# A decoder layer on one core: a new order of shared blocks and routed tiles, and joined turns

**Profile.** The page is one execution under the profiler, slowest core; times in us unless marked ns, Lnnn a source line. Parts: engine busy times, 40 slices in busy tenths (PEclk is TensorE's granted clock), DMA queues, the critical chain, the costliest instruction groups (busy, mean ns, idle before and its releaser), DMA issues.

```text
span 749.3 us, 14812 instructions
## 1 busy us (share of the span) xinstructions
PE 608.1 (81%) x5639; PEld 450.4 (60%) x5639; DVE 469.2 (63%) x1061; ACT 302.9 (40%) x698; POOL 248.6 (33%) x314
## 2 busy tenths in 40 slices
PE   7898778787877788889878779869987788449992
PEld 6444554357666567446756558526866568348891
DVE  6987878787545557868745546778744554633532
ACT  5844431243255544313344545323344555223540
POOL 7762336184111105445210014526201112541014
PEclk9999999798999989979999999999998999968996
DMA  8942000010211100311021100122011110221312
GB/s 208 314 146 64 2 2 1 1 58 15 57 50 56 37 30 22 87 41 44 22 71 51 49 30 15 51 68 68 15 36 50 50 37 15 71 80 44 113 47 84
DMA packets 44470, 43.15 MB, mean 58 GB/s; under 512 B 9769, under 2 KB 41842, under 8 KB 44402
## 3 DMA queue, kind: packets, MB, share of 16 engines
q1 hardware_dynamic: 39426, 31.98, 14.6%
q0 software_dynamic: 3072, 8.39, 3.5%
q10 hardware_dynamic: 1904, 1.84, 0.7%
HBM read 26.07 MB, written 16.12 MB: 56 GB/s over the span
## 4 chain that ended last, share of the span: by engine, by line
PE 50%; DVE 26%; POOL 7%; ACT 7%; issue 6%; DMA 1%; POOLq 0%; DVEq 0%
DVE nm L1957 5%; DVE A L1875 4%; PE bank L1187 3%; PE bank L1395 3%; PE bank L1191 3%; PE bank L1302 2%; PE bank L1406 2%; PE bank L1270 2%; PE bank L1192 2%; PE bank L1193 2%; PE bank L1272 2%; PE bank L1271 2%; PE bank L1479 2%; PE bank L1525 2%; POOL xs_rows L724 2%
## 5 line engine op out<-in xcount | busy, mean ns | idle before, releaser
L808 POOL TENSOR_SCALAR_AFFINE_SELECT A<-A 128x512 f32<-128x512 f32 x56 | 34.0, 640 | 255.3 <-ACT A L1068 255.2
L1875 DVE TENSOR_TENSOR A<-bank,decay 128x512 f32<-128x512 f32 x128 | 77.9, 679 | 7.5 <-PE bank L1395 7.3
L712 POOL TENSOR_TENSOR hT<-hb,hT 128x256 fp32r<-128x256 f32 (+1 forms) x48 | 35.1, 732 | 100.8 <-ACT hT L911 100.7
L1298 PE MATMUL bank<-wD,hT 128*128 x60 | 23.1, 385 | 43.7 <-DVE hT L1796 43.7
L1790 DVE TENSOR_TENSOR xTf<-bank,xTf 128x256 fp32r<-128x256 f32 x60 | 25.3, 421 | 50.9 <-ACT xTf L922 50.9
L1191 PE MATMUL bank<-xTf,wH 128*128 128x256 f32 x176 | 56.2, 319 | 0.6 <-ACT A L941 0.6
L1819 DVE TENSOR_TENSOR hb<-hb,bank 128x256 f32<-128x256 f32 (+1 forms) x48 | 20.1, 419 | 55.3 <-ACT hb L918 55.1
L1187 PE MATMUL bank<-A,wA 128*128 128x512 f32 x96 | 48.4, 647 | 7.5 <-DVE A L1730 6.9
L1395 PE MATMUL bank<-rbdV,A 32*128 32x512 f32 x256 | 47.0, 701 | 9.0 <-DVE A L1875 4.3
L1192 PE MATMUL bank<-xTf,wH 128*128 128x256 f32 x176 | 52.7, 299 | 0.0
L1193 PE MATMUL bank<-xTf,wL 128*128 128x256 f32 x176 | 52.6, 299 | 0.0
(11 more groups left out here) (262 smaller groups left out, 1676.6 us busy)
## 6 DMA issues: line engine op xcount, KB each, us to landing
A<-xs_rows SPq DMA_DIRECT2D x60, 128.0 KB, 2.1
ys_rows<-A SPq DMA_DIRECT2D x60, 128.0 KB, 1.7
A<-in_x SPq DMA_DIRECT2D x4, 512.0 KB, 4.1
res<-in_x SPq DMA_DIRECT2D x4, 512.0 KB, 4.7
out_x<-res SPq DMA_DIRECT2D x8, 256.0 KB, 2.2
xs_rows<-hb SPq DMA_DIRECT2D x1, 1920.0 KB, 14.1
rawW<-in_L_ffn_w_gate SPq DMA_DIRECT2D x2, 704.0 KB, 6.4
rawW<-in_L_ffn_w_up SPq DMA_DIRECT2D x2, 704.0 KB, 6.9
```

Of the source, the lines that this page charges most:

```text
L1298: mm(o, h2[:, 0, 0:P], wDf[:, bass.ds(e * C + DH * C, C)], start=True, stop=False, skip_group_check=True)
L1875: tt(att[:, (u % 2) * 4 + i, :].rearrange("p (j t) -> p j t", j=4), PS[SCORE_BANKS[(4 * u + i) % 7]][:, :].rearrange("p (j t) -> p j t", j=4),
```

**Timings so far.**

| what | value |
|---|---|
| three runs | 752.52, 758.68, 758.82 us |
| median | 758.68 us |
| the profiled execution's own time | 751.06 us |
| its span | 749.3 us |
| TensorE, matmuls (PE) | 608.1 us busy, 81% |
| VectorE (DVE) | 469.2 us, 63% |
| ScalarE (ACT) | 302.9 us, 40% |
| GpSimd (POOL) | 248.6 us, 33% |

**Computes.**

```python
x = x + attn(layernorm(x))                     # decay attention, 32 heads of 8
x = x + xattn(layernorm(x), ctx)               # 16 heads of 16, causal softmax
h = layernorm(x)
shared = (silu(h @ sw_gate) * (h @ sw_up)) @ sw_down
top_w, top_i = top_k(softmax(h @ router_w.T), 2)           # weights then scaled to sum 1
routed = sum over the two experts e of top_w * ((silu(h @ w_gate[e]) * (h @ w_up[e])) @ w_down[e])
out = x + routed + sigmoid(h @ shared_gate_w) * shared
```

**Patch.** The order of items becomes an explicit list: in the first three groups six shared blocks, three routed tiles, then four times one shared block and three routed tiles, then two shared blocks; in the last group nine shared blocks, all routed tiles, three shared blocks. Each batch of the woven part then has one tick at point a, two at b and one at c (before: one, one, two); the key scores stand between b and c. The turns (transposes) of tile r+1 and of the hidden rows of tile r-1 share one PSUM bank, one ScalarE copy and one VectorE subtraction. Products that had 48, 64 or 96 rows have 128, with zeroed weight rows. In the tail two shared blocks stand ahead of the ranking, the mixing of the group before stands behind the token placing, and VectorE instead of GpSimd makes the low halves of shared blocks.

```diff
-    TAIL_AHEAD = SFB
+    TAIL_AHEAD = 9
+        WOVEN = shared(*range(SFB)) + routed(0, 1, 2)
+        for b in range(GB):
+            WOVEN += shared(SFB + b) + routed(*range(3 * b + 3, 3 * b + 6))
+        WOVEN += shared(SFB + GB, SFB + GB + 1)
+        LAST = shared(*range(TAIL_AHEAD)) + routed(*range(RT)) + shared(*range(TAIL_AHEAD, FN))
+        ITEMS = [WOVEN] * (NG - 1) + [LAST]
...
+        def turns_in(f):
+            first = item(f, "r", 0)
+            at = {}
...
+            else:
+                at[first - 1] = [("x", 0)]
+                for r in range(RT + 1):
+                    at[item(f, "r", r) if r < RT else item(f, "r", RT - 1) + 1] = [("x", r + 1)] * (r + 1 < RT) + [("h", r - 1)] * (r > 0)
+            return at
...
+        def down_tick(f, kind, i):
+            at = item(f, kind, i)
+            if kind == "s" or late(f):
+                return at + 2
+            return item(f, "r", i + 1) if i + 1 < RT else at + 1
...
-        COUNT = dict(n0=1, n1=2, n2=2, n3=2, n4=1, n5=1, y0=2, r0=1, r1=1, r2=1)
+        COUNT = dict(n0=1, n1=2, n2=2, n3=1, n4=1, n5=2, y0=1, r0=1, r1=1, r2=1)
         for b in range(GB):
-            for p, k in (("a", 1), ("b", 1), ("c", 2)):
+            for p, k in (("a", 1), ("b", 2), ("c", 1)):
                 COUNT[f"x{b}{p}"] = k
...
             def ffn_tick(f, n):
-                if high_late(f, n):
-                    low_part(f, shared_at(f, n - 1))
-                if high_now(f, n):
-                    low_part(f, shared_at(f, n))
-                if n >= TICKS - 4:
-                    gather(f, 2 * (n - TICKS + 4))
-                    gather(f, 2 * (n - TICKS + 4) + 1)
+                if not late(f):
+                    for m in (high_late(f, n), high_now(f, n)):
+                        if m is not None:
+                            low_part(f, m)
+                if n >= TICKS - 2:
+                    for q in range(4):
+                        gather(f, 4 * (n - TICKS + 2) + q)
...
+            def turned_high(f, n):
+                act.wait_ge(turned, turns_by(f, n))
...
+                act.activation(split_units(f, n, 0), split_source(f, n), ACT.Copy).then_inc(t_hi, 1)
...
-                mm(o, h2[0:I2, 0, P:2 * P], wDf[0:I2, bass.ds(e * C + DM * C, C)], start=False, stop=False, skip_group_check=True)
-                mm(o, h2[0:I1, 1, P:2 * P], wDf[0:I1, bass.ds(e * C + DM * C, C)], start=False, stop=True,
+                mm(o, h2[:, 0, P:2 * P], wDf[:, bass.ds(e * C + DM * C, C)], start=False, stop=False, skip_group_check=True)
+                mm(o, h2[:, 1, P:2 * P], wDf[:, bass.ds(e * C + DM * C, C)], start=False, stop=True,
                    skip_group_check=True).then_inc(down_done, 1)
...
             for n in range(TICKS):
+                if n == 2:
+                    rank_tokens(NG - 1)
                 ffn_tick(NG - 1, n)
...
+            def turned_low(f, n):
+                dve.wait_ge(t_hi, turns_by(f, n))
+                tt(split_units(f, n, 1), split_source(f, n), split_units(f, n, 0).bitcast(F32), ALU.subtract).then_inc(t_lo, 1)
...
+                if late(g):
+                    ffn_tick(g, 0)
+                    ffn_tick(g, 1)
+                    copy_rank(g)
+                    place_tokens(g)
+                    for n in range(2, 5):
+                        ffn_tick(g, n)
...
-                if g:
+                if late(g):
+                    routed_out(g - 1, 0)
+                    ffn_tick(g, 5)
+                    routed_out(g - 1, 1)
+                elif g:
                     copy_rank(g)
+                    routed_out(g - 1, 0)
+                    routed_out(g - 1, 1)
```

More of the change, by code:

```diff
@@ L131, in decoder_layer @@
         xm = A[:, R2 + 1032:R2 + 3080].rearrange("p (s n) -> p s n", s=4)
-        yg = [A[:, R2 + 3080 + q * C:R2 + 3080 + (q + 1) * C] for q in range(3)] + [rk[:]] + [ring[:, q, :] for q in range(4)]
+        yg = [A[:, R2 + 3080 + q * C:R2 + 3080 + (q + 1) * C] for q in range(4)] + [ring[:, q, :] for q in range(4)]
         att = A[:, R2:R2 + 4096].rearrange("p (s n) -> p s n", s=8)
@@ L449, in down_lag, with shared, routed @@
-        def down_lag(f):
-            return 1 if f + 1 < NG else 2
+        def shared(*ms):
+            return [("s", m) for m in ms]
+        def routed(*rs):
+            return [("r", r) for r in rs]
+        WOVEN = shared(*range(SFB)) + routed(0, 1, 2)
[3 more added lines that the diff above has]
+        LAST = shared(*range(TAIL_AHEAD)) + routed(*range(RT)) + shared(*range(TAIL_AHEAD, FN))
@@ new lines, in decoder_layer, with item, item_at, late @@
+        ITEMS = [WOVEN] * (NG - 1) + [LAST]
+        assert all(len(items) == NI for items in ITEMS)
+        def item(f, kind, i):
+            return ITEMS[f].index((kind, i))
+        def item_at(f, n, kind):
+            return ITEMS[f][n][1] if 0 <= n < NI and ITEMS[f][n][0] == kind else None
+        def late(f):
+            return f + 1 == NG
+        def turns_in(f):
+            first = item(f, "r", 0)
+            at = {}
+            if late(f):
+                at[first - 1] = [("x", 0), ("x", 1)]
+                for r in range(RT + 1):
+                    at[item(f, "r", r) if r < RT else item(f, "r", RT - 1) + 1] = [("x", r + 2)] * (r + 2 < RT) + [("h", r - 1)] * (r > 0)
+            else:
+                at[first - 1] = [("x", 0)]
+                for r in range(RT + 1):
+                    at[item(f, "r", r) if r < RT else item(f, "r", RT - 1) + 1] = [("x", r + 1)] * (r + 1 < RT) + [("h", r - 1)] * (r > 0)
+            return at
@@ new lines, in decoder_layer, with turns_by, turn_of, turn_bank @@
+        TURNS = [turns_in(f) for f in range(NG)]
+        TURN_BASE = [sum(len(t) for t in TURNS[:f]) for f in range(NG)]
+        def turns_by(f, n):
+            return TURN_BASE[f] + sum(at <= n for at in TURNS[f])
+        def turn_of(f, kind, r):
+            return next(turns_by(f, n) for n in TURNS[f] if (kind, r) in TURNS[f][n])
+        def turn_bank(f, n):
+            return 3 + turns_by(f, n) % 2 if late(f) else 4
+        def hidden_slot(f, kind, i):
+            if kind == "s":
+                return i % 2 if i < SFB or late(f) else 0 if i == FN - 1 else 1
+            return i % 2 if late(f) else 0
@@ new lines, in split_units, with split_source @@
+        def split_units(f, n, z):
+            at = [z * 2 + r % 2 if kind == "x" else 8 + 2 * hidden_slot(f, "r", r) + z for kind, r in TURNS[f][n]]
+            return units[:, at[0]:at[-1] + 1:max(1, at[-1] - at[0]), :]
+        def split_source(f, n):
+            w = len(TURNS[f][n])
+            return PS[turn_bank(f, n)][:, 0:w * HT].rearrange("p (w t) -> p w t", w=w)
+        def down_tick(f, kind, i):
[3 more added lines that the diff above has]
+            return item(f, "r", i + 1) if i + 1 < RT else at + 1
@@ new lines, in downs_at, with downs_to, slot_freed @@
+        def downs_at(f, n):
+            return [("r", r) for r in range(RT) if down_tick(f, "r", r) == n] + [("s", m) for m in range(FN) if down_tick(f, "s", m) == n]
+        DOWNS = [sum((downs_at(f, n) for n in range(TICKS)), []) for f in range(NG)]
+        assert all(len(d) == NI for d in DOWNS)
+        def downs_to(f, kind, i):
+            return f * NI + DOWNS[f].index((kind, i)) + 1
+        def slot_freed(f, kind, i):
+            slot = hidden_slot(f, kind, i)
+            for k, j in reversed(DOWNS[f][:DOWNS[f].index((kind, i))]):
+                if hidden_slot(f, k, j) == slot:
+                    return downs_to(f, k, j)
+            for k, j in reversed(DOWNS[f - 1]) if f else ():
+                if hidden_slot(f - 1, k, j) == slot:
+                    return downs_to(f - 1, k, j)
+            return 0
@@ L453, in loads_before, with y_ahead, shared_bank, low_made @@
+        def y_bank(f, r):
+            return 0 if late(f) else 5 + (f * NI + down_tick(f, "r", r) + 1) % 2
+        def y_ahead(f, n):
+            done = [r for kind, r in downs_at(f, n - 1) if kind == "r"]
+            return done[0] if done and not late(f) else None
+        def shared_bank(f, half):
+            return 2 if late(f) and half else 7
+        def low_made(f, m):
+            return (s_lo_end, m + 1) if late(f) else (s_lo, f * FN + m + 1)
         def loads_before(f, r):
@@ L491, in high_late @@
         def high_late(f, n):
-            return n >= 1 and shared_at(f, n - 1) is not None and n - 1 not in AT_END
+            return item_at(f, n - 1, "s") if n - 1 not in AT_END or late(f) else None
         def high_now(f, n):
-            return shared_at(f, n) is not None and n in AT_END
+            return item_at(f, n, "s") if n in AT_END and not late(f) else None
         HIGH_AT = dict(n1=(3, 4), n2=(5, 6))
@@ L552, in ffn_tick @@
                     load_tile(f, 1)
[L553 to L558, removed]
+                for kind, r in TURNS[f].get(n, ()):
+                    if kind == "x" and r + 2 < RT:
+                        load_tile(f, r + 2)
```

(167 more changed lines are left out.)

186 lines of the change are left out of this document (61 added, 125 removed).

**Estimate beforehand.** The tail was taken as bound by a chain, not a busy engine, the woven part as having TensorE busy about eight tenths. 758.7 us less 15 (tail) less 7 (woven part) gives 737 us, range 723 to 751.

**Effect.** Run time went down by 3.7%.

| what | before | after |
|---|---|---|
| median, us | 755.6 | 727.25 (726.96 to 728.17) |
| profiled execution, us | 751.06 | 728.17 |
| its span, us | 749.3 | 726.4 |
| TensorE busy, us | 608.1 | 584.6 |
| VectorE busy, us | 469.2 | 472.0 |

The median of before takes in one run made beside the changed kernel. The ratio of the times is 0.963, with a 95% interval from 0.957 to 0.968: the changed kernel is faster by 3.7%, or 28.3 us between the medians. The two profiled executions lie 22.9 us apart, as that of before was shorter than each of the four runs behind its median.

A forecast was written before the change was run, and what follows sets the result against it.

The forecast's parts named there:

- The forecast of 737 us: Whole kernel: 758.7 us less 15 in the tail less 7 in the woven part; faster by over 1%: 0.81.
- the 22 us of the sum: Whole kernel: the forecast gains together, 15 us from the tail and 7 us from the woven part.
- The products on 128 rows keep their columns and change nothing.: Products filled up to 128 rows: their columns stay the same, so no time is gained or lost.
- The tail, 15 us forecast: Behind the last router: scatters some 5 us earlier, routed tiles some 10, gathers within 3 us of the last tile, not 8.
- The woven part, 7 us forecast from half of a 43.7 us wait: Routed down product's wait on the subtracted hidden half: half would be 21 us, wider copies and the pair give most back.
- both waits of a batch: Woven part: 24 waits of 1.8 us, two per batch, fitting two tiles that queue on ScalarE behind the exponentials.
- The slow side, one tile that no longer covers exponentials and selects: Woven part: TensorE waits 3 us more in each of twelve batches, 36 us, giving 780 us; slower: 0.07.

**Why the prediction was right in its size and wrong in two steps.**

The measured cause first. Two parts of the change made the kernel faster: the full 128 rows, and the order of the tail. With the old row counts put back alone the changed kernel took 746.4 instead of 727.3 us, 19.1 us more; with the tail's order put back alone it took 741.6 us, 14.4 us more. The new order of the woven part and the joined turns brought nothing: without the full rows the woven part took 533.2 us, 13.0 more than the 520.2 us before, and TensorE stood still there for 96.8 us instead of 84.8. With the full rows it took 517.0 us in the new order, and 514.5 in the old one. That fits the sum of the two parts, 33.5 us, which is more than the 28.3 us between the medians. The full rows and the new tail over the old woven order were not run.

- **The forecast of 737 us, in a range from 723 to 751.** The time, 727.25 us, lies inside. Between the two profiled executions the gain was 22.9 us, close to the 22 us of the sum; between the medians it was 28.3. The sum started from 758.7 us, while later runs of the kernel before had medians of 752.6 and 753.0. It came out by luck in part: the tail gave 7 us more than forecast, the woven part 4 us less, and what the woven part gave came from a term that the forecast had put at nothing.

- **"The products on 128 rows keep their columns and change nothing."** This step failed. Columns are not all: the 48-row product of each routed tile started 0.21 us behind its neighbour, and the next product 0.31 us behind it, where 0.12 is usual. A tile in the tail took 2.35 us before and 2.00 after. With the old row counts put back it took 2.38 us. With 96 rows for both short products the whole took 724.5 us, and products of 64 rows followed each other at 0.12 us, so a short count itself was not the price; the change to 48 rows and back was. The Trainium skill says in "TensorEngine Tiling (Array Packing)", Key Properties, that a change of the tiling mode drains TensorE; its list of configurations, in Available Configurations, has rows of 128, 64 and 32. The traces agree as far as they go: 96 rows behind 128 cost no time, and 48 rows cost it on both sides (0.21 and 0.31 us). That the 48 rows ran in another mode is not shown. Packed shared blocks had 64 rows and were filled, too; their share of the 19.1 us was not measured apart. In the kernel before, the full rows alone gave 738.6 against 753.0 us, 14.4 us, about half of the whole gain.

- **The tail, 15 us forecast.** It became 22.2 us shorter. The mechanism held: shared blocks fill the time in which TensorE had waited 9.0 us for the choice of experts and 7.6 us for a low half that GpSimd made only behind its scatters. Scatters came 3.7 us earlier (5 were forecast), the first routed down product 10.4 (10), and the gathers started 2.4 us behind the last tile's down product instead of 8.2 us (3 and 8). The term left out is the 5.0 us by which the run of routed tiles became shorter, which is the rows again. With the old order of the tail the tail took 109.3 us instead of 91.0; with only its start put back 101.2 us.

- **TensorE's clock in the tail.** It was granted 0.84, 0.70 and 0.83 of full speed in the three stretches of 10 us from 660 us on, behind a wait of 9 us; in the changed kernel it was granted 1.00 in each of the same three stretches, where none of its waits was over 1.0 us; its own slow stretch lay earlier, 0.50 from 643 to 648 us, behind a wait of 3.3 us. Before, the products of the shared blocks began 0.21 us apart for the first 4 us behind that wait, at the level of 1.2 GHz, and 0.12 us apart later, at 2.4 GHz. The prediction had no term for this; it lies within the tail's gain, and its share was not measured apart.

- **The woven part, 7 us forecast from half of a 43.7 us wait.** This step failed, too. The woven part fell by 3.2 us, and not in this way: TensorE's busy time fell by 14.4 us, and it stood still for 11.2 us more. The prediction put both waits of a batch behind the exponentials. Only one stood there: TensorE waited 1.75 us at 413.94 us for a half that ScalarE turned to only behind four exponentials of 2.07 us together. The other, 2.17 us at 424.81 us, stood behind VectorE's reduction of the maxima, 2.29 us. In the changed kernel a shared block stands at that place, and TensorE waits for the maxima themselves, 19.6 us over the kernel where it was 3.3. A batch waited 3.9 us before (1.75 and 2.17) and 3.8 us after (1.35, 0.54 and 1.90). With the tick moved back behind the key scores these three waits were unchanged, and the kernel took 717.8 us, less and not more: moving the tick had gained nothing.

- **The slow side, one tile that no longer covers exponentials and selects.** It did not come: ahead of the attention products of the woven groups TensorE stood still for 0.8 us in all (0.7 before).

What stays open in part: the changed kernel's profile reached the tail at 635.4 us, and three kernels with nearly the same code ahead of the tail did at 627.5 to 628.7 us. Against the one with 96 rows (628.1 us) both pieces are seen. At the beginning 3.2 us: ten of the steps that build the decay table on VectorE took 5.6 us, and 2.7 us in both the kernel before and the one with 96 rows, so the change did not cause it. In the woven part 4.1 us: TensorE stood still equally long (96 us in both) but was busy 421.0 us instead of 416.9, with 4024 recorded products against 4023. An estimate from the mean granted clocks of the two profiles, 0.930 of 726.4 us and 0.936 of 719.6, gives the changed kernel's some 10 us more at 1.2 GHz. Why the clock and the steps of the table differed is not shown. Runs of one kernel lie up to 7.6 us apart (713.0 to 720.6 us with the tick moved back), so single microseconds of one profile's woven part carry little weight.

**What to carry to other kernels.**

Look at the start-to-start steps of the products before calling a row count free: a 48-row product between full ones cost some 0.35 us in each tile of the tail, and zeroed weight rows took it away. Fill a chain's wait with work that is already ready, and keep that work's helpers off the engine that drives the chain; that gave 18.3 us of the tail here. A wait that ends on another engine's long instruction, here the 2.29 us reduction, was not removed by moving the waiting work: look for what stands in that engine's order at the new place.

**What was not expected of the hardware.**

The full rows gave 16.2 us to the woven part in the new order (533.2 to 517.0 us), but 5.7 us in the old one (520.2 to 514.5 us). In the new order TensorE's busy time fell by 15.4 us and its standing still by 0.8; in the old order the busy time fell by 10.4 us, and it stood still for 4.7 us more. So part of the saving went into waits; why the busy time fell less is not shown. And TensorE counted as busy, 10.00 of 10 us, between 690 and 700 us of the kernel before, a stretch in which every tile of 2.35 us lost 0.35 us to the 48-row product. The busy share hid the loss; the steps between starts showed it.
